# Moving the adds and one normalising of a mixture-of-experts combining between GpSimd, ScalarE and VectorE

## The diff under test

GpSimd's residual add goes to VectorE, two steps behind a group's moments. VectorE's add of the two loaded blocks goes to GpSimd, which starts it as soon as both loads of its group have landed. ScalarE normalises all four tiles of a group in place of three, and VectorE no longer normalises any. The shift (minus mean times reciprocal) is one operation on 128x4 in place of three on 128x1.

```diff
@@ GpSimd
-                def add_x1(n):
-                    need(g, s_yna, n)
-                    need(g, s_ynv, n)
-                    g.tensor_tensor(ys[:, n], ys[:, n], x1[:, CG * n:CG * (n + 1), :], ALU.add).then_inc(s_ot, 1)
-                in_turn(GROUPS, [(0, add_x1)])
+                def both(n):
+                    g.wait_ge(s_in[n], 32)
+                    g.tensor_tensor(ys[:, n], ys[:, n], yb[:, n], ALU.add).then_inc(s_ys2, 1)
+                in_turn(GROUPS, [(0, both)])
@@ ScalarE
                 def normal(g):
                     need(a, s_sh, g)
-                    for i in range(CG - 1):
+                    for i in range(CG):
                         ins = a.activation(ys[:, g, i, :], ys[:, g, i, :], ACT.Identity, bias=c_sh[:, g, i:i + 1], scale=c_rs[:, g, i:i + 1])
@@ VectorE
                 def moments(g):
-                    v.wait_ge(s_in[g], 32)
-                    v.tensor_tensor(ys[:, g], ys[:, g], yb[:, g], ALU.add).then_inc(s_ys2, 1)
                     need(v, s_var, g, 2)
                     need(v, s_ys2, g)
@@
                     need(v, s_rs, g)
-                    for i in range(CG - 1):
-                        ins = v.tensor_scalar(c_sh[:, g, i:i + 1], c_mv[:, g, i, 0:1], c_rs[:, g, i:i + 1], -1.0, ALU.mult, ALU.mult)
-                    ins.then_inc(s_sh, 1)
-                    i = CG - 1
-                    v.tensor_scalar(ys[:, g, i, :], ys[:, g, i, :], c_mv[:, g, i, 0:1], c_rs[:, g, i:i + 1],
-                                    ALU.subtract, ALU.mult).then_inc(s_ynv, 1)
-                in_turn(GROUPS, [(0, moments), (1, inverse), (0, combined)])
+                    v.scalar_tensor_tensor(out=c_sh[:, g, :], in0=c_mv[:, g, :, 0], scalar=-1.0, in1=c_rs[:, g, :],
+                                           op0=ALU.mult, op1=ALU.mult).then_inc(s_sh, 1)
+
+                def add_x1(g):
+                    need(v, s_yna, g)
+                    v.tensor_tensor(ys[:, g], ys[:, g], x1[:, CG * g:CG * (g + 1), :], ALU.add).then_inc(s_ot, 1)
+                in_turn(GROUPS, [(0, moments), (1, inverse), (0, combined), (2, add_x1)])
```

More of the change, by code:

```diff
@@ L1635, in build @@
             s_in = [sem(f"c_in{g}") for g in range(GROUPS)]
-            (s_ys2, s_st, s_var, s_sd, s_rs, s_sh, s_yna, s_ynv, s_ot, s_out) = (
-                sem("c_" + n) for n in ("ys", "st", "var", "sd", "rs", "shift", "yna", "ynv", "ot", "out"))
+            (s_ys2, s_st, s_var, s_sd, s_rs, s_sh, s_yna, s_ot, s_out) = (
+                sem("c_" + n) for n in ("ys", "st", "var", "sd", "rs", "shift", "yna", "ot", "out"))
             first_v = choice[0:TOKENS].rearrange("(u v s p) d -> s u p v d", v=CG, s=STEPS, p=P)
```

## The computation

```python
def _layernorm(x, axis=-1, eps=1e-05):
    m = jnp.mean(x, axis=axis, keepdims=True)
    v = jnp.var(x, axis=axis, keepdims=True)
    return (x - m) / jnp.sqrt(v + eps)
...
    y = jnp.zeros((N, Dm), x.dtype).at[disp_tok].add(gated.reshape(E * cap, Dm))
    return y.reshape(B, T, Dm)
x = L0_attn_x                                    # 8 x 1024 tokens of 128
x = x + _layernorm(_L0_attn_ref(...), axis=-1)   # x1 in the kernel
x = x + _layernorm(_L0_ffn_ref(_layernorm(x, axis=-1), ...), axis=-1)
```

## The kernel as it stood

| what | value |
|---|---|
| median of 3 runs | 945.03 us (944.18 to 947.79) |
| the profiled execution: its time / its span | 947.09 us / 945.4 us |
| first load of the combining issued, end of the span | 879.3 us, 945.4 us |
| 890 to 930 us, busy of 40 us: VectorE (DVE) | 38.29 us |
| the same: ScalarE (ACT) | 17.50 us |
| the same: GpSimd (POOL) | 16.39 us |
| moved by DMA from 880 on, in stretches of 10 us | 273, 303, 324, 176, 79 GB/s; 68 GB/s in the last 15.4 us |

### One profiled run, no edit

One profiled execution on the slowest core, in us unless ns is written; L12 is line 12 of the kernel. 1 busy time (PEld: TensorE's weight loads), 2 busy tenths in 40 slices (PEclk: granted clock), 3 DMA queues, 4 the chain that ended last, 5 costly groups with the idle time before them and its releaser, 6 DMA issues. The chain is left out here.

```text
span 945.4 us, 15492 instructions
## 1 busy us (share of the span) xinstructions
PE 670.3 (71%) x4133; PEld 532.5 (56%) x4133; DVE 663.1 (70%) x2367; ACT 455.4 (48%) x1170; POOL 461.1 (49%) x550
## 2 busy tenths in 40 slices
PE   7456999999999993999899411128498777786000
PEld 3225677777777762989899301114397666675000
DVE  7656999999999963699898586789243233332595
ACT  4764566766667654788775200016243323232143
POOL 7502666766667662234333410000577777777233
PEclk8876999999999996999999555555699999989555
DMA  9920000000000005000000057000323222211882
GB/s 218 367 89 1 1 1 1 1 2 1 1 2 1 1 1 154 26 2 2 2 0 1 1 84 98 0 0 0 91 74 76 75 73 75 75 51 50 228 245 71
DMA packets 73232, 52.95 MB, mean 56 GB/s; under 512 B 11744, under 2 KB 67048, under 8 KB 72896
## 3 DMA queue, kind: packets, MB, share of 16 engines
q1 hardware_dynamic: 67312, 41.61, 16.6%
q0 software_dynamic: 5120, 10.37, 4.1%
q10 hardware_dynamic: 720, 0.05, 0.1%
HBM read 28.04 MB, written 24.18 MB: 55 GB/s over the span
## 5 line engine op out<-in xcount | busy, mean ns | idle before, releaser
L817 DVE SCALAR_TENSOR_TENSOR s_cv<-s_pU,tap_w,s_cv 128x256 f32<-128x256 f32 x384 | 159.6, 477 | 20.0 <-ACT s_cv L761 19.6
L1709 POOL DMA_INDIRECT e_xg<-token_rows,token_of x80 | 82.0, 1025 | 143.3 <-issue 137.5
L1768 ACT ACTIVATE e_h<-e_pH,e_b 128x256 f32<-128x256 f32 x160 | 64.8, 470 | 123.5 <-PE e_pH L1744 123.5
L1716 POOL DMA_INDIRECT choice_rows<-e_yo,choice_of x80 | 80.6, 1007 | 25.6 <-issue 19.9
L637 POOL TENSOR_TENSOR s_xa<-s_xt,arena 128x512 f32<-128x512 f32 x32 | 34.4, 1076 | 103.1 <-ACT s_xt L779 103.1
L1754 PE MATMUL e_pO<-e_w,e_h 128*128 128x128 f32 x640 | 82.4, 285 | 0.0
L666 PE MATMUL s_pU<-arena,w_in 128*128 128x262 f32 x256 | 72.3, 407 | 11.8 <-DVE s_cv L817 8.4
L1744 PE MATMUL e_pH<-e_xgT,e_w 128*128 128x256 f32 x320 | 79.4, 393 | 1.2 <-DVE e_xgT L1800 1.2
L761 ACT ACTIVATE s_cv<-s_pU,tap_b,tap_w 128x256 f32<-128x256 f32 x128 | 65.6, 560 | 28.2 <-PE s_pU L666 27.6
L1754 PEld LDWEIGHTS e_pO<-e_w,e_h 128*128 128x128 f32 x640 | 78.9, 201 | 0.1
L1800 DVE COPY e_xgT<-e_pT 128x256 f32<-128x256 f32 x40 | 17.0, 425 | 86.7 <-PE e_pT L1734 86.7
(11 more groups left out here) (265 smaller groups left out, 1833.2 us busy)
## 6 DMA issues: line engine op xcount, KB each, us to landing
choice_rows<-zrow SPq DMA_DIRECT2D x16, 512.0 KB, 6.6
arena<-choice_rows SPq DMA_DIRECT2D x32, 256.0 KB, 4.9
token_rows<-arena SPq DMA_DIRECT2D x8, 520.0 KB, 13.3
n_x<-in_L_attn_x_dram SPq DMA_DIRECT2D x8, 512.0 KB, 7.6
arena<-in_L_attn_x_dram SPq DMA_DIRECT2D x8, 512.0 KB, 4.6
e_w<-in_L_ffn_W_dram SPq DMA_DIRECT2D x16, 256.0 KB, 3.5
out_dram<-arena SPq DMA_DIRECT2D x16, 256.0 KB, 2.3
decay_rows<-arena SPq DMA_DIRECT2D x2, 1024.0 KB, 4.8
```

Of the source, the lines that this page charges most:

```text
L817: v.scalar_tensor_tensor(out=by_tile(cv[:, p % 2, m, :]), in0=columns(m)[:, :, tap:tap + P], scalar=tap_w[:, m, tap:tap + 1], in1=by_tile( ...
L1709: g.indirect_dma_start(xg[:, n % RING, i, :], None, table, bass.IndirectOffsetOnAxis(ap=token_of[:, G * n + i:G * n + i + 1], axis=0), bou ...
L1716: g.indirect_dma_start(choice, bass.IndirectOffsetOnAxis(ap=choice_of[:, G * n + i:G * n + i + 1], axis=0), yo[:, n % RING, i, :], None, b ...
L1768: ins = a.activation(hb[:, n % 2, f, :], pH[n % 2][half_][:, ROWS * c:ROWS * (c + 1)], ACT.Silu, bias=be1[:, expert(n), f:f + 1])
```

## Timing with the edit

Change in run time: -1.7%.

The changed kernel took 929.61 us (median; 927.99 to 931.95) against 945.18 us before: a ratio of 0.9831, with a 95% interval of 0.9809 to 0.9854. That is 15.6 us, or 1.7%, faster. The profiled execution took 930.17 us, with a span of 928.4 us, 17.0 us less than before.

What follows compares the result with a forecast made beforehand. VectorE was taken to bound the combining: 2.13 us a group plus about 0.3 of waiting gives 2.45, moments ending near 923, and with the 12 us tail 935 us (about 931.5 without collisions); range 930 to 941.

Steps and rivals of the forecast that it cites:

- That VectorE bounds the combining, and what it is relieved of: Combining: VectorE sets the 3.2 us a group; losing 0.81 and 0.46, gaining about 0.2, it needs 2.13 us.
- The operations of 0.81 and 0.46 us: VectorE's work per group in the combining: the fourth tile's normalising (0.81 us) and three shifts (0.46 us), both taken away.
- That VectorE and GpSimd would still collide, for 0.3 us a group: Combining: VectorE's add and shift, each with two SBUF inputs, may wait for GpSimd's adds, making 2.45 us a group.
- That the loads would limit the last groups: End of combining: last load issued at 911.6, landing some 5 us later, puts last moments at 919 or 920, not 933.4.
- That the tail behind the last moments would keep its 12 us: After the last group's moments: two normalisings, an add and the store still take 12 us.
- The rival, that each GpSimd add holds VectorE up in full: Combining: each GpSimd add of 1.25 us stalls VectorE fully, 3.4 us a group, about 948 us; slower given 0.03.

## Afterwards

### Why the prediction was wrong by its size

**The main cause of the outcome.** The kernel became 15.6 us faster (929.61 against 945.18) for two reasons. VectorE, which bounds the combining before and after, went from 3.20 to 2.42 us a group, worth 11.7 us over 15 steps. And GpSimd's drain, the 8.3 us instruction with which its queue ends the stage, left the path to the end, worth 4.4 us of the tail. Moving the adds did most of it: the exchange of the adds alone gave 12.9 us, with a pace of 2.63 us and the drain off the path; moving the normalising to ScalarE alone gave 5.5 us, with a pace of 2.84 us and the drain still on it. The two do not add up: together they would be 18.4 us. The forecast was a gain of 10 us (935, range 930 to 941); 929.61 lies just under the range.

**That VectorE bounds the combining, and what it is relieved of: right.** The operations of 0.81 and 0.46 us left VectorE, and without collisions the step took 2.02 us (forecast 2.13). Of the 0.81 us, 0.47 was waiting for GpSimd's add, as the forecast had read; the exchange of the adds removes most of that even where VectorE keeps the normalising, which then took 0.41 us.

**That VectorE and GpSimd would still collide, for 0.3 us a group: right in mechanism and nearly in size.** The forecast pace was 2.45 us, the measured one 2.42, of which about 0.4 are waits. That the two agree so closely is in part luck, as the step without waits was 0.11 us shorter than forecast and the waits 0.1 us longer. In the trace the shift took 0.16 us alone and up to 1.10 beside GpSimd's add, with which it ended; the residual add took 0.65 and once 1.68. With the normalised tiles in PSUM and a shift with one tensor input, VectorE's residual adds stayed at 0.66 to 0.69 us beside GpSimd's adds of 1.26. This agrees with the Trainium skill, "SBUF — State Buffer", section "Who interferes with whom": a VectorE instruction with two SBUF inputs contends with a GpSimd instruction that reads SBUF, and the one that comes second waits in full. Freeing VectorE from the waits did not make the kernel faster (930.60 us, ratio 0.9839 against 0.9831), since the four shifts cost about what the waits had cost.

**That the loads would limit the last groups: wrong, without effect.** Without collisions the forecast let the loads set the end of the moments. GpSimd's last add began at 915.2 us, released by its loads, but VectorE took that group's statistics only at 919.3: VectorE stayed the limit.

**That the tail behind the last moments would keep its 12 us: wrong, and this is the step that failed.** It measured 12.4 us before and 8.0 us after. The forecast counted two normalisings, an add and a store, and took what was left as fixed. But before the change, after the last store had landed, all engines had waited 4.6 us for GpSimd, whose drain ends 7.0 us after its last add; with GpSimd's work over at 916.5 us the drain was over at 923.5 and cost nothing. With the last group's residual add alone given back to GpSimd, the time rose to 935.58 us (ratio 0.9882 against 0.9831, 4.8 us), with the pace unchanged and the 4.7 us wait back. With the 4.4 us of the tail in the sum, the forecast of 935 would have been about 930.6, within 1 us of the measurement. Another 1.3 us between the two profiled spans lie ahead of the combining, in code that the change does not touch; over the six traces the first load of the combining came anywhere between 878.0 and 879.3 us.

**The rival, that each GpSimd add holds VectorE up in full: wrong here, but not far-fetched.** It wanted 3.4 us a group. With the normalising alone moved to ScalarE and the adds left where they were, every second one of VectorE's adds met GpSimd's just after that had begun, and took 1.73 us in place of 0.65; the pace was 2.84 us and the gain 5.5 us. The exchange of the adds alone gave 12.9 us: the pace fell to 2.63 us although VectorE kept all its kinds of work, because the normalising waited 0.07 us on average where it had waited 0.47 (408 and 806 ns, against 340 alone), and the drain was off the path.

The exchange alone took 0.57 us a group from VectorE's pace, more than the 0.40 of those waits. The timelines show where the rest went. A step without waits took 2.46 us there, against 3.19 before the change: 0.54 us less from the start of the normalising to the next operation (0.25 in place of 0.79), and 0.18 us less from the start of VectorE's add to the start of the statistics behind it (0.57 in place of 0.75). This second interval, where nothing collides, is about 0.75 us in both kernels in which the statistics read the sum that the add has just made, and about 0.57 us in the four in which they read another group; that this dependence is what costs the 0.18 us was not tried by itself. The mean of 2.63 lies above 2.46 because the first step waits for a load and two others collide.

### What to carry to other kernels

Before a tail is taken as fixed, look at the queue records of the stage's end: which engine's drain ends last, and how long after its last work. An engine with a long drain should get the early work of the last stage, not the late work: here the last add alone was worth 4.8 us. When work moves between VectorE and GpSimd, ask of each operation how many SBUF inputs it has and when GpSimd's operation will be released beside it. No rule for this comes out of the runs: GpSimd's adds that were released by loads cost VectorE about 0.13 us a group with the adds exchanged alone, but 0.4 in the changed kernel; those released by the same chain of steps cost 0.7 with the normalising alone moved, as they hit VectorE's add in every second step. It takes the timeline of the new order to tell.

### What the runs showed of the hardware that was not expected

GpSimd's drain took 8.25 to 8.41 us at the end of this stage in all six traces, whether anybody waited for it or not, and ended about 7 us after GpSimd's last add in each of them. At the ends of the four earlier stages of the kernel before, it took 0.44, 1.37, 0.50 and 0.44 us. This stage is the only one in which GpSimd issues indirect DMAs (160 of them); whether these make the difference was not tried.

VectorE's shift with one tensor input and per-partition scalars (128x1) showed no waiting: three took 0.46 us beside GpSimd's add and 0.46 without it, while the normalising on 128x128, of the same instruction, went from 0.34 to 0.87 us. The normalising has one tensor input as well, so the number of tensor inputs alone does not tell which operation waits.
